# Softmax gate and selective scan on 16 images: the next image's loading and normalisation placed in the last group of scans, with three drive buffers

**Trace summary.** How to read it: one execution, slowest core, us unless ns; L and a number is a source line. 1 busy time by engine, 2 the same in 40 slices (tenths; PEclk the granted TensorE clock), 3 DMA queues, 4 the chain that set the end, 5 groups by cost and what they waited for, 6 DMA issues and landing times.

```text
span 18534.0 us, 169714 instructions
## 1 busy us (share of the span) xinstructions
PE 12024.9 (65%) x56736; PEld 7980.4 (43%) x56736; DVE 16488.4 (89%) x11489; ACT 11381.5 (61%) x16018; POOL 13560.6 (73%) x6660
## 2 busy tenths in 40 slices
PE   4747747477574775747757477484774747747477
PEld 2534535345353453534535345253552534525345
DVE  8998989989898898988989889898898988989889
ACT  6656666565665656656566565665656656566565
POOL 4958949589495894948849488494884949849498
PEclk7979879798797987979879798797987979879798
DMA  3434424344243442434524345242452424524244
GB/s 90 155 97 144 156 88 154 97 146 156 86 154 97 147 158 85 155 94 148 160 83 155 93 149 160 82 156 92 150 160 83 157 90 151 158 84 157 89 153 149
DMA packets 1365622, 2371.86 MB, mean 128 GB/s; under 512 B 145766, under 2 KB 278758, under 8 KB 1364726
## 3 DMA queue, kind: packets, MB, share of 16 engines
q1 hardware_dynamic: 1364742, 2361.00, 40.0%
HBM read 2284.14 MB, written 76.28 MB: 127 GB/s over the span
## 4 chain that ended last, share of the span: by engine, by line
DVE 41%; POOL 22%; PE 13%; ACT 13%; issue 9%; DMA 1%; DVEq 0%; SPq 0%; POOLq 0%
DVE psum L1134 14%; POOL drive L977 13%; DVE arena L1066 12%; DVE prod L1134 9%; POOL prod L967 5%; ACT psum L895 5%; DVE prod L1146 4%; ACT L740 2%; PE psum L684 2%; PE psum L584 2%; POOL arena L952 2%; POOL xT L993 2%; PE psum L604 2%; PE psum L496 1%; ACT L855 1%
## 5 line engine op out<-in xcount | busy, mean ns | idle before, releaser
L977 POOL TENSOR_TENSOR drive<-arena 128x1024 f32<-128x1024 f32 x4096 | 9620.3, 2360 | 1113.6 <-DVE prod L1134 674.3
L895 ACT ACTIVATE psum<-arena,amat 128x512 f32<-128x512 f32 x8192 | 5314.8, 681 | 4179.1 <-DVE prod L1146 3553.9
L1134 DVE TENSOR_TENSOR_SCAN psum<-psum,drive 128x1024 f32<-128x1024 f32 x2816 | 6445.3, 2289 | 406.9 <-POOL drive L977 292.5
L684 PE MATMUL psum<-ident,prod 128*128 128x128 f32 x32768 | 4683.3, 299 | 1782.0 <-DVE prod L1146 1748.9
L684 PEld LDWEIGHTS psum<-ident,prod 128*128 128x128 f32 x32768 | 4169.5, 156 | 2981.5 <-DVE prod L1146 2342.4
L1146 DVE TENSOR_TENSOR prod<-psum,arena 128x1024 f32<-128x1024 f32 x2816 | 3448.6, 1225 | 367.1 <-DVE psum L1134 6.4
L1134 DVE TENSOR_TENSOR_SCAN prod<-psum,drive 128x1024 f32<-128x1024 f32 x1280 | 2926.4, 2286 | 566.8 <-ACT psum L895 454.1
L967 POOL TENSOR_TENSOR prod<-prod,arena 128x1024 f32<-128x1024 f32 x1280 | 3017.8, 2358 | 0.0
L993 POOL TENSOR_TENSOR xT<-xT,arena 128x512 f32<-128x512 f32 x256 | 314.4, 1272 | 3331.0 <-DVE arena L1079 3331.0
L1066 DVE CUSTOM_DVE_ANT_0 arena<-arena 128x4096 f32<-128x4096 f32 x512 | 2226.3, 4419 | 63.4 <-ACT arena L762 63.4
L584 PE MATMUL psum<-raw,cdiag 128*128 128x512 f32 x3584 | 1984.3, 662 | 436.9 <-ACT raw L812 436.7
(11 more groups left out here) (116 smaller groups left out, 10754.8 us busy)
## 6 DMA issues: line engine op xcount, KB each, us to landing
arena<-bc_rows SPq DMA_DIRECT2D x8192, 256.0 KB, 3.7
arena<-x SPq DMA_DIRECT2D x256, 256.0 KB, 7.3
arena<-x_rows SPq DMA_DIRECT2D x128, 512.0 KB, 4.5
out<-osb SPq DMA_DIRECT2D x256, 256.0 KB, 3.9
bc_rows<-arena SPq DMA_DIRECT2D x128, 64.0 KB, 3.0
x_rows<-arena SPq DMA_DIRECT2D x128, 4.0 KB
win<-win_t SPq DMA_DIRECT2D x1, 1024.0 KB
wout<-wout_t SPq DMA_DIRECT2D x1, 512.0 KB
```

Source lines behind the costliest of these rows:

```text
L684: last = nc.tensor.matmul(ybank[:, kk, m * P:(m + 1) * P], prod[:, w % SLOTS, kk, m * P:(m + 1) * P], ident[:], start=False, stop=(w % NS ...
L895: nc.scalar.activation(hbank[:, w % 2, kk, :], dt_sb[:, q, k, :], ACT.Exp, scale=amat[:, k, s:s + 1]).then_inc(s_da, 1)
L977: nc.gpsimd.tensor_tensor(drive[:, w % 2, :, :], u_sb[:, q, 2 * half:2 * half + 2, :], b_sb[:, w % 4:w % 4 + 1, :].to_broadcast([P, 2, GT] ...
L1134: nc.vector.tensor_tensor_scan(wide(state), wide(decay), wide(drive[:, w % 2, :, :]), 0.0, ALU.mult, ALU.add).then_inc(s_h, 1)
```

**Old kernel.**

- Time, median of 3: 18,537.55 us (18,534.05 to 18,539.48)
- Profiled execution, its span: 18,535.77 us, 18,534.0 us
- VectorE busy: 16,488.4 us, 89%
- GpSimd busy: 13,560.6 us, 73%
- TensorE busy, its weight loads: 12,024.9 us, 65%; 7,980.4 us, 43%
- ScalarE busy: 11,381.5 us, 61%
- DMA, share of the 16 engines: 40%
- One output tile on VectorE after the last group: 0.48 + 0.42 us
- One turning copy on ScalarE, mean: 0.67 us
- SiLU of z on ScalarE, and a table load: 1.91 us, 1.28 us

**Reference program.**

```
x = x + gate * gn(x)                      # gn: group norm, 32 groups of 8 channels
    x0, x2, x1 = g.w1 + b1, g.w3 + b3, g.w2 + b2         for g = gn(x), 4096 places
    sm[n, m] = softmax over n of x0[n] * x1[m]            4096 x 4096 for each image
    gate[m] = sigmoid(sum over n of x2[n] * sm[n, m])
x = x + mamba(gn(x)) + gn(x)              # 64 sequences of 64 steps per image
    xc, z = gn(x) @ W_in                  512 inner channels each
    xc = silu(causal 4-tap convolution of xc);  dt, B, C = from xc @ W_xproj
    h = exp(dt * A) * h + (dt * xc) * B   16 states per inner channel
    y = sum over states of h * C + xc * D;  y = y * silu(z)
    out = rmsnorm(y @ W_out) * ln_w
```

**Modification.** The next image is loaded, turned and normalised while the last group of scans of the current one runs, at pairs given by new tables. Its moments come from sums that ScalarE gathers with the turning copy and with a square about a shift; the three rows are taken from the turned image with scaled weights; they are spread by halves; the extremes of x0 come from a 32 x 128 copy of it instead of the spread rows. The last output of an image is placed in the first tiles of the next image's softmax, and so are the normalised values, now written by ScalarE in tiles 6 to 21. There are three drive buffers instead of two, and several steps of the tables move. The diff is cut to its core; where lines of the kernel before are replaced, mostly the new ones are shown.

```diff
-XC_PE = (0, 8, 17, 26)
+XC_PE = (0, 10, 17, 26)
-OUT_PE = (5, 13, 21, 29)
-XC_ACT = (4, 13, 22, 30)
-CONV_ACT = (11, 19, 28, 36)
+OUT_PE = (5, 13, 21, 30)
+XC_ACT = (4, 13, 22, 29)
+CONV_ACT = (10, 18, 27, 35)
-RT_ACT = (50, 52)
-ZSILU_ACT = 20
+RT_ACT = (49, 52)
+ZSILU_ACT = 24
-Z_ACT = (41, 43, 57, 62)
-XD_ACT = 45
+Z_ACT = (41, 44, 57, 62)
+XD_ACT = 44
-OUT_DVE = (13, 21, 28, 36)
-U_POOL = (50, 54, 2, 5)
+OUT_DVE = (12, 19, 26, 36)
+U_POOL = (52, 56, 4, 6)
-POOL_PAIRS = (1, 4, 7, 10, 14, 18, 20, 23, 26, 29)
+POOL_PAIRS = (2, 4, 7, 10, 14, 17, 20, 23, 26, 29)
+RC = NG // 2
+LOAD_SP = (1, 1, 2, 2, 3, 4, 5, 5, 6, 7, 8, 8, 9, 10, 11, 11)
+TURN_PE = (2, 2, 3, 4, 4, 5, 6, 6, 7, 8, 8, 9, 10, 10, 11, 12)
+TURN_ACT = (4, 4, 5, 6, 6, 7, 8, 8, 9, 10, 10, 11, 12, 12, 13, 14)
+LAST_RT_ACT = (2, 3)
+LAST_OUT_PE = (28, 35, 42, 50)
+LAST_OUT_ACT = (35, 42, 51, 57)
+LAST_OUT_DVE = (37, 43, 51, 59)
+MOMENTS_DVE = 14
+GROUP_PE = (15, 16)
+GROUP_DVE = (15, 16, 18)
+ROOT_ACT = 18
+BIAS_PE = 18
+BIAS_ACT = 20
+ROWS_PE = (19, 20, 21, 22, 24, 25, 26, 27)
+ROWS_ACT = (25, 29)
+ROWS_SP = (25, 30)
+SPREAD_SP = (27, 31)
+EXTREMES_DVE = 30
+COLUMNS_PE = 31
+STORE_SP = 31
+OUT_TILE = 1
+GT_TILE = 6
+DRIVES = 3
-H_CREDIT = 2
+H_CREDIT = DRIVES
...
+                    if following is not None:
+                        for i in steps(LOAD_SP, w):
+                            if i == 0:
+                                sp.wait_ge(s_h, n * PAIRS + H_CREDIT)
+                            elif i == 8:
+                                sp.wait_ge(s_sum, n * PAIRS + SUM_CREDIT)
+                            elif i == 12:
+                                sp.wait_ge(s_bt, n * DK)
+                            load_x(following, *divmod(i, 2))
+                    if following is not None:
+                        for f in steps(ROWS_SP, w):
+                            store_rows(f, following)
+                        for f in steps(SPREAD_SP, w):
+                            spread_rows(f, following)
+                    if not proj and w == STORE_SP:
+                        store(of_batch(out, n // NG), n - 1, GJ * (NG - 2))
...
+            def store_rows(f, b):
+                sp.wait_ge(s_r3d, b * 2 + (f + 1))
+                sp.dma_start(seq(x_rows[f].rearrange("i (c n) -> (i c) n", c=RC)),
+                             raw[0:3 * RC, f, :, TAPS - 1:]).then_inc(s_r3s[f], 16)
+            def spread_rows(f, b):
+                sp.wait_ge(s_r3s[f], b * 16 + 16)
+                for i, row in enumerate((0, 2)):
+                    sp.dma_start(x01t[TILES // 2 * f:TILES // 2 * (f + 1), i, :],
+                                 x_rows[f, row:row + 1, :].rearrange("o (m p) -> (o m) p", p=P)).then_inc(s_x1l, 16)
+                for i in range(2):
+                    sp.dma_start(x02[:, i, f * TOK // 2:(f + 1) * TOK // 2],
+                                 x_rows[f, i:i + 1, :].to_broadcast([P, TOK // 2])).then_inc(s_x02[f], 16)
...
 # TensorE
+            def ahead(w, b):
+                n = b * NG
+                for q in steps(TURN_PE, w):
+                    c, h = divmod(q, CC)
                     if h == 0:
                         pe.wait_ge(s_xl[c], b * 32 + 32)
+                    if q > 1:
+                        pe.wait_ge(s_xtd, b * (NG * CC) + (q - 1))
+                    elif b:
+                        pe.wait_ge(s_dt, n * DK)
+                        pe.wait_ge(s_zd, n * DK)
                     for m in range(GTILES):
+                        last = nc.tensor.transpose(pbank[:, q % 2, m * P:(m + 1) * P],
                                                    xin[:, c, m, h * P:(h + 1) * P], ident[:])
+                    last.then_inc(s_xtf, 1)
+                if w == GROUP_PE[0]:
+                    pe.wait_ge(s_xtd, b * (NG * CC) + NG * CC)
+                    group_means(b, 0)
+                if w == GROUP_PE[1]:
+                    group_deviations(b, 0)
+                if w == BIAS_PE:
+                    pe.wait_ge(s_w3, b + 1)
                     for h in range(CC):
+                        last = nc.tensor.matmul(pbank[0:3 * RC, 0, 0:1], w3r[:, h, :], gn[:, 1, h:h + 1],
+                                                start=(h == 0), stop=(h == CC - 1))
+                    last.then_inc(s_b3f, 1)
+                for c in steps(ROWS_PE, w):
+                    f, r = divmod(c, RC)
+                    if c == 0:
+                        pe.wait_ge(s_b3, b + 1)
+                    elif r == 0:
+                        pe.wait_ge(s_r3d, b * 2 + f)
                     for h in range(CC):
+                        last = nc.tensor.matmul(pbank[0:3 * RC, 0, :], w3s[:, h, RC - 1 - r:4 * RC - 1 - r],
+                                                xT[:, h, c * GT:(c + 1) * GT],
+                                                start=(r == 0 and h == 0), stop=(r == RC - 1 and h == CC - 1))
+                    if r == RC - 1:
+                        last.then_inc(s_r3f, 1)
+                if w == COLUMNS_PE:
+                    softmax_columns(b)
+            def softmax_columns(b):
+                pe.wait_ge(s_x1l, b * 64 + 64)
+                pe.wait_ge(s_r3d, b * 2 + 2)
+                nc.tensor.matmul(abank[:, 0:TILES], x01t[:, 1, :], ident[0:TILES, 0:TILES], start=True,
+                                 stop=True)
+                pe.wait_ge(s_ext, b + 1)
+                for i in range(2):
+                    last = nc.tensor.matmul(abank[:, (i + 1) * TILES:(i + 2) * TILES],
+                                            ext[:, i:i + 1].to_broadcast([TILES, P]), ident[0:TILES, 0:TILES],
+                                            start=True, stop=True)
+                last.then_inc(s_x1f, 1)
...
+                    if i == 0 and following is not None:
+                        pe.wait_ge(s_xtd, following * (NG * CC) + NG * CC)
...
+            def output_last(n, q, following):
                 pe.wait_ge(s_od, n * GTILES + OUT_CREDIT)
+                if following is not None:
+                    pe.wait_ge(s_nm, following + 1)
...
 # ScalarE
+            def turned(q, b):
+                c, h = divmod(q, CC)
+                act.wait_ge(s_xtf, b * (NG * CC) + (q + 1))
+                nc.scalar.activation(xT[:, h, c * GT:(c + 1) * GT], pbank[:, q % 2, :], ACT.Copy,
+                                     accum_out=sums1[:, h, c:c + 1]).then_inc(s_xtd, 1)
+            def square_about_shift(q, b):
+                c, h = divmod(q, CC)
+                if q < CC:
+                    act.wait_ge(s_xtd, b * (NG * CC) + (q + 1))
+                    nc.scalar.activation(shift[:, h:h + 1], sums1[:, h, 0:1], ACT.Copy,
+                                         scale=-1.0 / GT).then_inc(s_shift, 1)
+                    act.wait_ge(s_shift, b * CC + (q + 1))
+                act.wait_ge(s_xtd, b * (NG * CC) + (q + 1))
+                if q:
+                    act.wait_ge(s_xsq, b * (NG * CC) + q)
+                nc.scalar.activation(xd, xT[:, h, c * GT:(c + 1) * GT], ACT.Square, bias=shift[:, h:h + 1],
+                                     accum_out=sums2[:, h, c:c + 1]).then_inc(s_xsq, 1)
+            def ahead(w, b):
+                for q in steps(TURN_ACT, w):
+                    turned(q, b)
+                    if q:
+                        square_about_shift(q - 1, b)
+                    if q == NG * CC - 1:
+                        square_about_shift(q, b)
+                if w == ROOT_ACT:
+                    group_stats(b, 0)
+                if w == BIAS_ACT:
+                    act.wait_ge(s_b3f, b + 1)
+                    nc.scalar.activation(b3s[0:3 * RC, 0:1], pbank[0:3 * RC, 0, 0:1], ACT.Identity,
+                                         bias=b3[0:3 * RC, 0:1]).then_inc(s_b3, 1)
+                    act.wait_ge(s_b3, b + 1)
+                for f in steps(ROWS_ACT, w):
+                    act.wait_ge(s_r3f, b * 2 + (f + 1))
+                    nc.scalar.activation(raw[0:3 * RC, f, :, TAPS - 1:], seq(pbank[0:3 * RC, 0, :]), ACT.Identity,
+                                         bias=b3s[0:3 * RC, 0:1]).then_inc(s_r3d, 1)
+            def softmax(b, last_group):
+                for f in range(2):
+                    act.wait_ge(s_x02[f], b * 32 + 32)
                 act.wait_ge(s_nm, b + 1)
                 for i in range(TILES):
                     if i >= 2:
                         act.wait_ge(s_eu, b * TILES + (i - 1))
+                    elif last_group is not None and i == 1:
+                        act.wait_ge(s_bt, last_group * DK + DK)
                     nc.scalar.activation(ee[:, i % 2, :], x0b, ACT.Exp, bias=nm[:, 2, i:i + 1],
                                          scale=x1c[:, i:i + 1], accum_out=den[:, i:i + 1]).then_inc(s_e, 1)
+                    if last_group is not None and i == 0:
+                        for k in (2, 3):
+                            copy_back(last_group, 1, k)
+                    if last_group is not None and OUT_TILE <= i < OUT_TILE + GTILES:
```

(96 more changed lines are left out.)

255 lines of the change are left out of this document (107 added, 148 removed).

**Outcome.** Faster: a run takes 5.3% less time than it did.

The changed kernel takes 17,548.29 us (median of 4, 17,543.1 to 17,562.38) against 18,537.85 us, a ratio of 0.9468 with a 95% interval of 0.9451 to 0.9484.

The account below looks back on a forecast made before the run. VectorE was taken to set the time, with a serial chain at each image boundary. 18,537 less 480 for boundaries and 150 for third buffer and retimed steps gave about 17,900 us; predicted 17,890, range 17,670 to 18,090.

Parts of the forecast that it names:

- 480 us from the image boundary: Image boundaries: moving fifteen of them into the last group of scans or behind the softmax saves 32 us each.
- 150 us for both: Outside the boundary: third drive buffer and retimed ScalarE steps together were counted as saving 150 us.
- at most 75 us of short waits for GpSimd: Scans: the third drive buffer removes at most these short waits, plus part of 292 us, mostly long waits at image starts.
- a part of 454 us of waits for decays: Scans: retimed ScalarE steps remove some of 454 us of VectorE waits; counted within 150 us shared with the third buffer.
- 42 us were to go and 10 to come back: Each boundary: of about 59 us, some 17 stay and 42 go; the last group of scans gains 10.
- The net of 32 us: Each moved boundary: 42 us saved less 10 us added, times 15 boundaries, giving 480 us.
- 59 us from the gate product of one boundary: One boundary: last gate product at 2324.67 us to first softmax product at 2383.61, a serial chain of about 59 us.
- bubble of 3 us: Each boundary: about 3 us of idle time stays while the output product fills, beside the four output tiles.
- the sixteen normalised values on ScalarE: Softmax: sixteen normalisations, up to 0.8 us each, make ScalarE slower than VectorE for sixteen tiles, costing about 4 us.
- 5 had been allowed: Last group of scans: 5 us a boundary allowed for ScalarE's added turning copies and squares, about 22 us of work.
- allowed as 4: Last group of scans: 4 us a boundary allowed for added small VectorE operations.
- 1 us a boundary had been allowed: Last group of scans: 1 us allowed for 4 MB of loads beside the row broadcasts.

**Why the time fell more than was forecast.**

**The main cause of the size.** The third drive buffer and the new tables of steps gave 534 us where 150 had been counted, because each gains most when the other is there. The forecast was 480 us from the image boundary and 150 us from the third drive buffer and the moved steps together. The boundary was nearly right: 475 us by its stages, 427 when run alone, where the later start of the first image and the longer softmax of the last are in it. The 534 us of the other two are by the stages, some 4.8 us in each of seven groups of scans an image (558 us as the difference to the kernel with the boundary alone), and that step of the forecast, "150 us for both", is the one that failed. With the third buffer alone the kernel took 18,324 us (209 less than its reference run), with the moved steps and pairs alone 18,391 (143 less), with the boundary alone 18,106 (427 less). These sum to 779, and the whole change gave 990. The missing 211 us come from the buffer and the tables together: added to a kernel that already had tables and boundary, the buffer was worth about 423 us, from 17,972 to 17,548.

**Why the two parts need each other.** The new tables put GpSimd's longer stretches in places where two drive buffers make VectorE wait: drive, product, drive around pair 4, and product and u product in front of the drive at pair 29. In the kernel with the tables alone pair 4 took 4.05 us instead of 2.20, pair 28 took 5.21 instead of 3.55, and the waits for drives grew from 367 to 644 us. Without the buffer the tables shortened a middle group by 1.1 us (112.4 to 111.3), with it by 3.1 us (110.8 to 107.7; the last figure is of the whole change, and the boundary alone left these groups at 112.5). With three buffers GpSimd is one drive ahead and both delays are gone (2.20 and 3.56 us). Moving three of GpSimd's four u products (dt times xc) one pair earlier with two buffers still in place gave 139 us of it back, from pair 28 mostly; pair 4 stayed at 3.77 us, since there the closeness of two GpSimd pairs is enough.

**That the third buffer could take at most 75 us of short waits for GpSimd and part of 292 us of long ones.** This ceiling was read from the list of waits, and it is wrong. The buffer alone gave 209 us, 1.6 us in each middle group. The smallest idle time in front of a VectorE instruction that the timeline of before prints is 0.15 us, and instructions in a row overlap by some 0.1 us (a product of 1.23 us is followed after 1.14); starts that came 0.07 to 0.24 us late, on a handful of pairs in each of 128 groups, so stand in no row and show only when the starts of scans are compared.

**That the retimed ScalarE steps could take a part of 454 us of waits for decays.** They did: these waits are 288 us with the tables alone. In the changed kernel they are 360 us, 36 of them in the last groups, where ScalarE has the next image to turn. But what the tables did besides was not looked for. Before, three of the four output tiles fell on pairs whose product is GpSimd's. There scaling and adding stand one behind the other and cost 0.83 us (pairs 14 and 18) or 1.3 us (pair 10). On a pair with VectorE's own product, which fills the wait between the two, they cost 0.49 us. All four are so placed after, which by these numbers is 0.83 + 0.83 + 1.32 - 3 x 0.49 = 1.5 us a group, 170 us in all. This was not run alone; it is read from the starts of the scans, and the kernel with the tables alone has the same spacings at these pairs.

**The boundary: 42 us were to go and 10 to come back.** The net of 32 us was right (31.7) by luck, since two errors cancel. 56.0 us went between the last scan and the softmax, less 5.6 for the slower softmax, so 50.4 and not 42. The stretch before was 63.2 us in the mean, counted from the end of the last scan, where the forecast took 59 us from the gate product of one boundary. No bubble of 3 us stood in front of the output tiles. And the sixteen normalised values on ScalarE cost 2.0 us and not 4 (the first image's softmax, which has no output tiles in it, went from 139.1 to 141.1 us). The last group grew by 18.7 us and not 10. Of that about 9 us are delays by ScalarE at pairs 6 to 13, 4.65 of them at one place, the scan of pair 13: the SiLU of z, a table load and two turning copies with their squares stand in front of its decay. 5 had been allowed. Another 11 us or so lie at pairs 14, 15 and 18, where the small operations of the statistics run, allowed as 4; elsewhere in the group the buffer and the tables gave some 2 us of it back, and 1 us was lost at the later pairs.

**Why the small operations were long.** Operations on 128 x 2 numbers took up to 2.34 us, each until the GpSimd multiplication beside it ended. With at most one operand of each read from SBUF they took 0.16 us beside the same product, the last group fell by 5.4 us, and the kernel took 17,492 us, 56 less than the changed kernel. The Trainium skill says it under SBUF — State Buffer, section "SBUF: two separate sides": VectorE and GpSimd share a pair of ports as an exclusive lock, which a VectorE operation needs when it has two SBUF inputs or runs in a two-port mode, and whichever comes second stands still until the other's instruction is done. The traces agree in both forms: 2.25 us with two SBUF inputs, 2.34 us for a scaling from SBUF to SBUF, 0.16 us through PSUM.

**Loads beside the scans.** 1 us a boundary had been allowed for the 4 MB of the next image. The loads took 8.5 us each to land (median) instead of 7.3. No wait of VectorE in these scans is put down to DMA, but some stand behind the loads all the same: TensorE waits for a load before it turns (5.06 us at one place), ScalarE stands 7.0 us a boundary in front of its turning copies, and the decays it makes next come late. VectorE's waits for decays at pairs 7, 10 and 11, where this happens, sum to 4.8 us a boundary. They are part of the 9 us above; how much of them would go with earlier loads was not run. GpSimd waits 75 us in all for the rows of B, all in these groups, but VectorE's waits for drives there are only some 4 us in all.

**What to carry to other kernels.**

A buffer and a schedule are one decision: price the buffer in the schedule that it makes possible, not in the old one, where the schedule has already been bent around its absence. Compare the distances between starts as well as the list of waits; many delays of 0.1 to 0.2 us can add up below what it prints. Follow a wait back through the engines: VectorE waited for ScalarE, ScalarE for TensorE, and TensorE for a load. Small VectorE steps that are put beside GpSimd's work should read from PSUM, or stand where GpSimd is idle; here that was worth 56 us.

**What the hardware showed that was not expected.**

A VectorE operation on 2 numbers a partition can last 2.34 us, because it stands until a GpSimd product of 2.35 us ends, where the same kind of operation takes 0.16 us with GpSimd idle; scans and products that read one operand from PSUM do not (2.28 and 1.23 us beside the same GpSimd work). And removing such a standstill hands part of it to the next operation of that kind: at pair 18 the scaling of the row weights went from 0.36 to 2.15 us when those in front of it became short, so that of a delay of 4.1 us only 0.85 were gained there.
